# Moving the attention steps one slot earlier, with scores and the product with V in one slot

## The edit

In slots of the FFN: query/key product from 2c+3 to 2c+2, scores from 2c+4 to 2c+3, softmax from 2c+5 to 2c+4, transposes from 2c+6 to 2c+5. The product with V stays at 2c+7. An odd slot j = 2c+3 now has on TensorE, in this order: gate/up, the product with V of pair c-2, the scores of pair c, the transposes of pair c-1. An even slot j = 2c+2 has gate/up and the query/key product of pair c. Before, the odd slot held gate/up, the product with V of pair c-2 and the query/key product of pair c, and the even slot behind it gate/up, the scores of pair c and the transposes of pair c-1. The list of uses of `ps_a` follows: from group 2 on the query/key product of pair 0 comes ahead of the last V projection.

```diff
 def qk_slot(c):
+    return 2 * c + 2
+
+
+def s_slot(c):
     return 2 * c + 3
 
 
-def s_slot(c):
+def soft_slot(c):
     return 2 * c + 4
 
 
-def soft_slot(c):
+def t_slot(c):
     return 2 * c + 5
-
-
-def t_slot(c):
-    return 2 * c + 6
 
 
 def o_slot(c):
@@ -105,7 +105,11 @@
 _A = [("q", 0, 0), ("q", 0, 1)] + [("v", 0, l) for l in range(4)] + [("q", 0, c) for c in range(2, NU)]
 _A += [("w", 0, l) for l in range(4)]
 for _a in range(1, NS):
-    _A += [("v", _a, l) for l in range(4)] + [("q", _a, c) for c in range(NU)] + [("w", _a, l) for l in range(4)]
+    if _a == 1:
+        _A += [("v", 1, l) for l in range(4)] + [("q", 1, 0)]
+    else:
+        _A += [("v", _a, 0), ("v", _a, 1), ("v", _a, 2), ("q", _a, 0), ("v", _a, 3)]
+    _A += [("q", _a, c) for c in range(1, NU)] + [("w", _a, l) for l in range(4)]
 BEFORE = {t: u for u, t in zip(_A, _A[1:])}
```

## The program it belongs to

```python
# x: (8, 4096, 1024) f32; 16 heads of 64; attention only inside blocks of 64 rows
def _L0_attn_ref(x, W_qkv, b_qkv, W_out, b_out):
    qkv = x @ W_qkv.T + b_qkv
    q, k, v = jnp.split(qkv, 3, axis=-1)
    q = q * scaling
    qb, kb, vb = (to_blocks(q), to_blocks(k), to_blocks(v))
    attn = jax.nn.softmax(jnp.einsum('bhnld,bhnmd->bhnlm', qb, kb), axis=-1)
    out = jnp.einsum('bhnlm,bhnmd->bhnld', attn, vb)
    ...
    return out @ W_out.T + b_out

def _L0_ffn_ref(x, w_gate, w_up, w_down):   # 1024 -> 3072 -> 1024, integer weights / 127
    ...
    h = jax.nn.silu(gate) * up
    return jnp.einsum('bsh,dh->bsd', h, wd)

x = _layernorm(x + _L0_attn_ref(x, ...), axis=-1)
x = _layernorm(x + _L0_ffn_ref(x, ...), axis=-1)
```

## The kernel as it stood

| | before |
|---|---|
| time, median of 3 | 1630.31 us |
| the profiled execution, its own time | 1643.69 us |
| its span, slowest core | 1642.0 us |
| spans of the 8 cores | 1619.3 to 1642.0 us |
| mean granted TensorE clock by core | 0.971 to 0.989 |
| PE busy | 1573.6 us (96%) |
| DVE busy | 838.5 us (51%) |
| ACT busy | 422.2 us (26%) |
| POOL busy | 217.2 us (13%) |

### Its profile

The page is one execution under the profiler, slowest core; times in us unless marked ns, Lnnn a source line. Parts: engine busy times, 40 slices in busy tenths (PEclk is TensorE's granted clock), DMA queues, the critical chain, the costliest instruction groups (busy, mean ns, idle before and its releaser), DMA issues.

```text
span 1642.0 us, 24085 instructions; the slowest of 8 cores (1619.3 to 1642.0 us)
## 1 busy us (share of the span) xinstructions
PE 1573.6 (96%) x8448; PEld 724.7 (44%) x8448; DVE 838.5 (51%) x1314; ACT 422.2 (26%) x609; POOL 217.2 (13%) x317
## 2 busy tenths in 40 slices
PE   4869999999799999999999999999999999999997
PEld 1434444444344444444444444444444444444443
DVE  1662566526555267543664446643665536644433
ACT  1412342023330233202440134302342024411110
POOL 2040113211202001022001210022000220002001
PEclk9867899999999999999999999999999999999999
DMA  9782799339933375414451243513444144312411
GB/s 156 140 139 42 145 172 190 109 81 212 231 87 122 89 211 162 116 52 143 141 156 64 89 143 129 154 52 104 143 137 119 52 141 141 129 65 83 150 63 52
DMA packets 57124, 201.35 MB, mean 123 GB/s; under 512 B 6192, under 2 KB 10288, under 8 KB 55984
## 3 DMA queue, kind: packets, MB, share of 16 engines
q0 software_dynamic: 25472, 85.99, 26.2%
q1 hardware_dynamic: 31536, 113.83, 20.7%
HBM read 218.67 MB, written 33.55 MB: 154 GB/s over the span
## 4 chain that ended last, share of the span: by engine, by line
PE 90%; DMA 6%; issue 1%; DVE 1%; ACT 1%; POOL 0%; POOLq 0%; SPq 0%; DVEq 0%; ACTq 0%
PE ps_f L529 39%; PE ps_f L545 20%; PE ps_a L433 12%; PE ps_a L413 7%; PE ps_a L487 7%; DMA ring<-wqk 3%; PE ps_t L463 2%; DMA wv_s<-wv 2%; DMA wqk_s<-ring 1%; PE ps_t L473 1%; PE ps_s L450 1%; PE ps_s L502 1%; DMA ring<-wgu_s 1%; DVE pm L760 0%; ACT pT L649 0%
## 5 line engine op out<-in xcount | busy, mean ns | idle before, releaser
L529 PE MATMUL ps_f<-x1T,ring 128*128 128x512 bf16 x3072 | 702.1, 384 | 12.3 <-DMA ring<-wgu_s 6.1
L529 PEld LDWEIGHTS ps_f<-x1T,ring 128*128 128x128 bf16 x3072 | 298.7, 99 | 368.9 <-issue 43.7
L545 PE MATMUL ps_f<-wd_s,hT 128*128 128x512 bf16 x1536 | 336.2, 379 | 1.0 <-DVE hT L780 1.0
L770 DVE SCALAR_TENSOR_TENSOR th<-th,ps_f 128x512 f32<-128x512 f32 x192 | 132.0, 687 | 394.3 <-ACT th L675 392.3
L545 PEld LDWEIGHTS ps_f<-wd_s,hT 128*128 128x128 bf16 x1536 | 149.4, 98 | 177.5 <-issue 1.5
L675 ACT ACTIVATE th<-ps_f 128x512 f32<-128x512 f32 x192 | 114.7, 597 | 307.3 <-PE ps_f L529 307.3
L433 PE MATMUL ps_a<-xT_s,ring 128*128 128x512 bf16 x768 | 173.9, 379 | 0.5 <-DMA ring<-wqk 0.4
L780 DVE TENSOR_TENSOR hT<-th,ps_f 128x512 bf16<-128x512 f32 x192 | 131.9, 687 | 61.5 <-PE ps_f L529 58.2
L827 DVE SCALAR_TENSOR_TENSOR x<-ps_f,x 128x512 f32<-128x512 f32 x64 | 44.2, 691 | 190.2 <-PE ps_f L545 190.2
L664 ACT ACTIVATE x1T<-ps_s 128x1024 bf16<-128x1024 bf16 x32 | 32.5, 1024 | 361.4 <-PE ps_s L502 361.2
L413 PE MATMUL ps_a<-wv_s,xT_s 128*128 128x512 bf16 x512 | 120.6, 393 | 4.6 <-DMA wv_s<-wv 4.6
(11 more groups left out here) (44 smaller groups left out, 811.0 us busy)
## 6 DMA issues: line engine op xcount, KB each, us to landing
ring<-wgu_s SPq DMA_DIRECT2D x144, 512.0 KB, 3.9
ring<-wgu POOLq DMA_DIRECT2D x48, 512.0 KB, 8.5
ring<-wqk_s SPq DMA_DIRECT2D x40, 512.0 KB, 3.6
x<-x POOLq DMA_DIRECT2D x32, 512.0 KB, 7.2
y<-x POOLq DMA_DIRECT2D x32, 512.0 KB, 3.1
wgu_s<-ring SPq DMA_DIRECT2D x24, 512.0 KB, 8.8
xT_s<-xT POOLq DMA_DIRECT2D x8, 1024.0 KB, 11.0
wd_s<-wd POOLq DMA_DIRECT2D x12, 512.0 KB, 11.0
```

Of the source, the lines that this page charges most:

```text
L529: i = tn.matmul(ps_f[:, b:b + 512], w[:, wi * 1024 + k * 128:wi * 1024 + (k + 1) * 128], x1T[:, k * 512:(k + 1) * 512], start=(k == 0), st ...
L545: i = tn.matmul(ps_f[:, b:b + 512], hT[:, m * 512 + l * 128:m * 512 + (l + 1) * 128], wd[:, m * E + half * 512:m * E + (half + 1) * 512], ...
L770: v.scalar_tensor_tensor(t, t, 1.0, ps_f[:, b:b + 512], ALU.add, ALU.mult).then_inc(v_st, 1)
```

## Forecast, written ahead of the run

TensorE was taken to set the time, its order alone counting: waits of 25.2 and 6.5 us less 4.4 us of breaks gave +27.3 us, so 1657.6 us, 8 in 10 between 1646 and 1667.

## Measured

The edit cost 2.0% of the run time.

The change makes the kernel slower: the ratio of the kernel after to the kernel before is 1.020, 95% interval 1.0175 to 1.0224, which on 1630.43 us is +32.6 us.

A forecast was written before the change was run, and what follows sets the result against it.

The forecast's parts named there:

- main mechanism: In FFN slots, TensorE's transposes wait until ScalarE has copied the previous product with V out of the single ps_t bank.
- The size of the wait: Slots 7 to 17: 0.6 us, 42 times, 25.2 us; slot 19: 0.86 to 1.0 us, 7 times, 6.5 us.
- The lower bound, 0.53 us: Bank free at 1.21 us or later, product with V and scores fill 0.68 us: TensorE stands at least 0.53 us.
- The upper one, 0.67 us: End of first attention group: traced wait of 1.0 us where transposes directly follow the product with V, less 0.33 us scores.
- The count of breaks: In 7 attention groups inside an FFN, short groups fall from 17 to 10: 49 breaks of 0.09 us go, -4.4 us.
- The forecast let no other engine in: Whole kernel: only what TensorE's own order gains or loses counts; no transfer and no other engine's total enters.
- Nothing absorbs it: FFN slots: TensorE works in order and its next gate/up stands behind the transposes, so the waits of 25.2 + 6.5 us count fully.

## Afterwards

### Why the prediction was right, and where its terms were off

The kernel got slower by 2.0% (1.0175 to 1.0224), about 32.6 us; 27.3 us slower was forecast, 1657.6 us with a range of 1646 to 1667, against 1661.9 and 1663.7 measured. The way and the main mechanism were right; that the number came so near was in part luck, as the sum at the end shows.

**The main cause.** The product with V and the transposes of the probabilities use one PSUM bank. The change puts the transposes into the same slot as the product with V of the pair before, with only the scores between them, so TensorE stands until ScalarE has copied the product out: 48 waits, 36.4 us in the list of waits of one core, where there was at most one of 1.0 us. With the transposes alone moved back one slot, and everything else of the change kept, the kernel took 1628.2 us, 0.9972 of the kernel before (0.9962 to 0.9982), and a steady FFN stage (the 24 slots of one group; stages 3 to 6 are alike on all cores) fell from 143.5 to 137.8 us, where the kernel before has 138.4. With the copy shortened from 0.69 to 0.47 us, the ratio fell from 1.020 to 1.014 and the stage by 1.5 us, which is 7 x 0.22. In these stages the loss is this wait, and over the whole kernel it comes to some 40 us, more than the slowdown; what stood against it follows.

**The size of the wait was too small.** The forecast took 0.6 us for each of the 42 slots where the scores lie between, and 0.93 us for the 7 where nothing does, 31.7 us in all. Measured from start to start, less what the short group in front takes by itself, it is 1.11 - 0.33 = 0.78 us and 1.45 - 0.35 = 1.10 us, so 6 x 0.78 + 1.10 = 5.8 us a stage and 40 us in all. The step that was off is the choice of a value between two bounds. The lower bound, 0.53 us, ended with ScalarE's instruction, but the transposes start 0.24 us after its end. The upper one, 0.67 us, was a wait of 1.0 us in the list of waits less 0.33 us of scores, and that list counts from the modelled end of the last matmul; from start to start, the same kind of wait is 1.10 us.

**The count of breaks was one too high.** A break is the extra time of a long group that a short one follows. Seven breaks of 0.09 us a stage were to go. A break stands where 16 long matmuls are followed by scores or by the product with V: 3.55 us instead of 3.45. In front of the 128x128 transposes there is none: with the transposes moved back, the 16 matmuls of a query/key product ahead of them take 3.45 us. So six breaks go, 0.6 us a stage, which is what 138.4 to 137.8 us shows; about 4 us in all, near the 4.4 forecast. "TensorEngine Tiling (Array Packing)" of the Trainium skill, section Key Properties, says that a change of the tiling mode drains the engine; the trace agrees in one direction only. The 0.1 us stands ahead of the 64-row and 64-column products and not ahead of the full-size transposes, but it stands neither on the way back to long products nor between the product with V and the scores: eight matmuls of the product with V take 0.35 us whichever follows. What the trace shows beside it is the weight load: at a break it starts together with the first matmul of the short group (both at 647.96 before the change), while that of gate and up starts 0.21 us ahead of the matmul (644.20 and 644.41). No run here takes the mode alone away, so the cause of the break stays open.

**A term was not seen.** The forecast let no other engine in. In FFN stage 0 three additions of the output bias on GpSimd (7 us) fall on VectorE's normalisation of the last pair (`pm`, part of the softmax). Before the change, only their tail did. Two instructions on VectorE took 8.2 us instead of 1.4 (3.9 before), and the transposes behind them waited 6.4 us (2.0 before). Behind that wait TensorE's granted clock was 0.50 for 4 us, 1.2 GHz of 2.4, which cost another 2.0 us; behind the wait of 2.0 us it stayed at 1.00. Stage 0 grew by 10 us on cores at the same clock, twice a steady stage's 5.1. With the additions cut to 8 of 1024 columns in both kernels, stage 0 took 135.0 and 128.1 us on core 0, 134.4 and 129.7 as a mean of the cores, 4.8 apart, so some 5 us of the 10 were the additions. The gap between the kernels fell from 32.6 to 27.7 us, which goes the same way but lies within the intervals. The term belongs to the earlier softmax and not to the earlier transposes: with the transposes moved back it stayed, the two instructions took 8.0 us and stage 0 136.3 us. The reverse, 1.9 us, lies in stage 2: there the kernel before had such a collision (140.3 us, and 138.4 with the additions cut), the kernel after has not. "SBUF — State Buffer" of the Trainium skill, section Who interferes with whom, has a VectorE instruction with two SBUF inputs contend with a GpSimd instruction that reads SBUF. The trace agrees: `pm`, both inputs in SBUF, was held, while the subtraction `ef`, one input of which is in PSUM, took its usual 1.41 us beside the same additions in the kernel before.

**"Nothing absorbs it" was wrong in one stage of seven.** TensorE was to pay every wait in full, having nothing to set against it. FFN stage 1 took 147.6 us before and 146.5 after as a mean of the eight cores, in place of 5.1 us more. In the kernel before, TensorE waited there for weight tiles, 3.4 to 9.5 us in all on every core. On core 0:

```profile
PE ps_f L529 <- DMA ring<-wgu_s: 5.8, 1, 5.8
```

The 16 matmuls behind this wait took 5.97 us instead of 3.55. In the kernel after core 0 has no such wait in this stage, and no core waits for tiles for more than 3.5 us; on four of them the transposes wait there for VectorE's normalisation instead, 1.9 to 2.4 us. Busy times of core 0 in the stage, first before and then after (length, busy us of each engine, granted clock, DMA share, GB/s):

```profile
325.00:472.00 147.00, 141.24 (x786) 64.51 (x785) 77.64 (x119) 48.24 (x71) 21.77 (x31) 0.98 0.72 167
```

```profile
336.00:480.00 144.00, 138.69 (x788) 64.78 (x787) 80.76 (x119) 47.66 (x71) 21.77 (x32) 1.00 0.76 171
```

The DMA engines are busy for 72 and 76% of the stage, against 56 and 57% in stage 2. In all six kernels the mean of stage 1 lies between 146.5 and 149.4 us, whether the copy is waited for or not. It is as if the stream of weights set this stage; that is read from the traces, and no run changed the stream, so this cause is argued and not shown. The stage gave back about 6 us.

**The sum.** 40 us for the waits, -4 for the breaks, +5 and -2 for the collisions, -6 in stage 1, about +33 us against 32.6 measured. The forecast came near by luck in part: a wait 8 us too small and a missed collision of 3 us stood against 6 us that were given back, which left it 5 us short.

### What to carry to other kernels

Before steps are brought closer together, list for each PSUM bank who writes it, who empties it and what lies between: here 1.45 us pass from the start of the product with V over ScalarE's copy to the earliest start of the transposes in the same bank, and where that product and what lies behind it fill less, TensorE stood every time. Price such a stall from start to start where the trace has one of its kind, not from the end of the copy or from the wait as the list counts it. A move by one slot also shifts every other engine's work, so look for what it will now meet, above all long GpSimd instructions beside VectorE instructions with all inputs in SBUF. Of this change, all but the moved transposes is worth keeping: 0.28% faster than before (0.18 to 0.38), and what it still loses in stage 0, 136.3 us against 131.6, goes with TensorE's 4.9 us of waiting for VectorE, held up beside the additions.

### What the runs showed of the hardware that was not expected

- From the end of ScalarE's copy to the start of the matmuls that waited for it: 0.24 us.
- A break of 0.10 us stands between long matmuls and the 64-row or 64-column products (3.55 us for 16 instead of 3.45), and none between long matmuls and 128x128 transposes. There is none on the way back either: eight matmuls of the scores take 0.33 us, and of the product with V 0.35, whatever follows; eight transposes take 0.45.
- GpSimd's three additions of 128x1024 (6.9 us) held two VectorE instructions of 64x512 for 8.2 us instead of 1.4, until the last addition was over. Ahead of FFN 0 one such instruction took 9.95 us beside four additions, and cutting them brought 6.9 us on core 0 of the kernel after (140.7 to 133.8).
- After TensorE had stood for 6.4 us, its granted clock was 0.50 for the next 4 us, and its work there took 9.45 us instead of 7.44; after a stand of 2.0 us it was 1.00.
